# Half of an image's copy out of PSUM moves from VectorE to ScalarE, in three of four chunks

### What is the reference?

```python
# conv half, on xn = layernorm(x)
x_proj = xn @ w_in + b_in
x1 = gelu(layernorm(depthwise3x3(xn) + dw_bias) * ln_gamma + ln_beta)
offset = x1 @ w_off + b_off                    # 8 groups x 9 taps x (x, y)
mask   = softmax(x1 @ w_mask + b_mask, over the 9 taps)
samp   = bilinear_gather(pad(x_proj), pixel + tap + offset)
x = x + sum_over_taps(samp * mask) @ w_out + b_out
# expert half, on t = layernorm(x)
w = top_2(softmax(x @ Wr + br)), normalised to sum 1
h_e = gelu((t * ln_g[e] + ln_b[e]) @ W1[e] + b1[e])
x = x + sum_over_top_2(w_e * (h_e @ W2[e] + b2[e]))
```

### What was edited?

VectorE's `image_out` is gone. ScalarE's `image_out` takes a list of images, and a second place in the tables says where it copies image 1: at place 20 in the first body, 23 in the second, and 21 in the third, the numbers that VectorE's table had. The two copies of 64 x 480 values are the same. Image 1 of the first chunk was already copied by ScalarE, ahead of the bodies.

```diff
-ACT_FIRST = {..., "image_out": 15.5, ...}     DVE_FIRST = {..., "image_out": 20, ...}
+ACT_FIRST = {..., 'image_out': [15.5, 20], ...}
-ACT_SECOND = {..., "image_out": 22.5, ...}    DVE_SECOND = {..., "image_out": 23, ...}
+ACT_SECOND = {..., 'image_out': [22.5, 23], ...}
-ACT_THIRD = {..., "image_out": 16.5, ...}     DVE_THIRD = {..., "image_out": 21, ...}
+ACT_THIRD = {..., 'image_out': [16.5, 21], ...}
...
-            def image_out(a):                                  # VectorE
-                dve.wait_ge(s_vps, 2 * a + 2)
-                if a == 1:
-                    dve.wait_ge(s_vz_rest, 16)
-                for g in range(2):
-                    ins = dve.tensor_copy(
-                        v[g * KC:(g + 1) * KC, 2 * a + 1, :, :, :, :, :].rearrange("p v q c g l -> p (v q c) g l")[:, :, g, :],
-                        image_ps(a, 1)[g * KC:(g + 1) * KC, 0:LOC * 3 * QC].rearrange("p (l n) -> p n l", l=LOC))
-                ins.then_inc(s_vd, 1)
...
-                        if n == at["image_out"]:               # VectorE's body
-                            image_out(j + 1)
...
-            def image_out(a, images=range(1)):                 # ScalarE
+            def image_out(a, images):
...
-                        if n == at["image_out"]:               # ScalarE's body
-                            image_out(j + 1)
+                        for i in range(2):
+                            if n == at["image_out"][i]:
+                                image_out(j + 1, range(i, i + 1))
```

More of the change, by code:

```diff
@@ L64 @@
             [17, 17.5, 20.5, 21, 21, 22.5, 25, 30], "outputs_t": [29.5, 30], "b2": 0, "first_table": 17.5}
[L65 to L75, removed]
+ACT_FIRST = {'pad_image': 6.5, 'project_high': 10, 'image_out': [15.5, 20], 'conv_gelu': 23.5, 'tap_exp': 34.5, 'distances': [31, 31, 31, 31, 31], 'samples_out': 10, 'zn_out': 14.5, 'router_exp': 26, 'hidden': [35.5, 35.5, 35.5, 35.5, 35.5, 35.5, 35.5, 35.5, 35.5, 35.5, 35.5, 35.5, 35.5, 35.5, 35.5, 35.5], 'outputs_out': [25.5, 5], 'first_exp': 14.5, 'first_distances': [6.5, 10, 10, 10, 10], 'w1_high': [1.5, 12.5, 27, 30.5]}
@@ new lines @@
+DVE_FIRST = {'input_stats': 0.5, 'input_norm': 3.5, 'input_low': 7.5, 'conv_stats': 15, 'project_low': 10.5, 'conv_norm': 22, 'positions': [24.5, 25.5, 25], 'rows': [27.5, 27.5, 29, 32], 'edges': 27, 'hats': 32.5, 'tap_weights': [34.5, 35.5], 'lane_sum': [16.5, 16.5, 24, 24, 33, 35, 3, 5], 'residual': 10, 'inner_norm': 32.5, 'zn_low': 17, 'route': [18, 23, 25.5], 'expert_weights': 26, 'b2': 0, 'bias_rows': 35, 'router_parts': 23, 'w1_low': [14.5, 23, 35.5, 35.5], 'outputs_in': [30.5, 26.5],  'first_logits': 5.5, 'first_rows': [2.5, 4, 4, 11, 12], 'first_edges': 5, 'first_hats': 8.5, 'first_weights': [14.5, 15]}
@@ L84 @@
             "outputs_t": [35.5, 35.5], "b2": 9.5}
[L85 to L100, removed]
+ACT_SECOND = {'pad_image': 9.5, 'project_high': 18, 'image_out': [22.5, 23], 'conv_gelu': 26, 'tap_exp': 28, 'distances': [30, 32.5, 32.5, 32.5, 32.5], 'samples_out': 11.5, 'zn_out': 20.5, 'router_exp': 29, 'hidden': [22.5, 22.5, 24, 24.5, 27.5, 27.5, 29, 29.5, 31.5, 32, 32, 33, 34, 34, 34.5, 34.5], 'outputs_out': [34, 34, 34.5, 35]}
@@ new lines @@
+ACT_THIRD = {'pad_image': 10, 'project_high': 14, 'image_out': [16.5, 21], 'conv_gelu': 26.5, 'tap_exp': 28.5, 'distances': [29.5, 29.5, 31, 33, 33], 'samples_out': 7.5, 'zn_out': 18.5, 'router_exp': 29, 'hidden': [22.5, 22.5, 24.5, 24.5, 25, 25, 27, 28, 29, 29.5, 30, 31, 32, 32, 33, 33], 'outputs_out': [30, 34, 34.5, 34.5]}
+DVE_SECOND = {'input_stats': 3, 'input_norm': 4.5, 'input_low': 9, 'conv_stats': 21, 'project_low': 18, 'conv_norm': 24, 'positions': [26.5, 28.5, 27.5], 'rows': [28.5, 29, 29.5, 32], 'edges': 32, 'hats': 32, 'tap_weights': [32, 32], 'lane_sum': [14, 17, 24.5, 25.5, 34.5, 34.5, 4.5, 6], 'residual': 12, 'inner_norm': 15, 'zn_low': 20.5, 'route': [21.5, 21.5, 28], 'expert_weights': 29.5, 'b2': 8.5, 'bias_rows': 10, 'router_parts': 20, 'w1_low': [0.5, 7, 17, 17.5], 'outputs_in': [35, 35.5]}
@@ L101 @@
+DVE_THIRD = {'input_stats': 7, 'input_norm': 7, 'input_low': 9, 'conv_stats': 21, 'project_low': 13, 'conv_norm': 22, 'positions': [25.5, 27, 26.5], 'rows': [28.5, 28.5, 29, 29.5], 'edges': 28.5, 'hats': 32, 'tap_weights': [31.5, 32], 'lane_sum': [16, 18.5, 20, 24.5, 32.5, 33, 2.5, 4], 'residual': 12.5, 'inner_norm': 14, 'zn_low': 17.5, 'route': [21, 22, 28], 'expert_weights': 35, 'b2': 25.5, 'bias_rows': 5, 'router_parts': 0, 'w1_low': [4, 7, 9.5, 15.5], 'outputs_in': [35, 35.5]}
 POOL_SECOND = {"tap_tree": [13.5, 29.5, 31.5, 35], "combine": [35.5, 35.5], "conv_rstd": 29, "inner_rstd": 16, "input_rstd":
@@ L108 @@
            "half_experts_t": 70.5, "half_router": 71.5}
[L109 to L118, removed]
+ACT_LAST = {'pad_image': 0, 'project_high': 61, 'image_out': [0, 0], 'conv_gelu': 23, 'tap_exp': 0, 'distances': [18.5, 37.5, 38.5, 42.5, 57.5], 'samples_out': 18, 'zn_out': 40.5, 'hidden': [48, 50.5, 51.5, 51.5, 51.5, 54, 54, 55, 55, 55, 55, 57, 57.5, 57.5, 59.5, 60.5], 'outputs_out': [56, 71.5], 'half_samples_out': 63.5, 'half_zn_out': 69.5}
+DVE_LAST = {'input_stats': 70.5, 'input_norm': 42.5, 'input_low': 0, 'conv_stats': 29.5, 'project_low': 0, 'conv_norm': 26, 'positions': [32, 32.5, 35], 'rows': [35.5, 44.5, 45.5, 55], 'edges': 56.5, 'hats': 40.5, 'tap_weights': [56.5, 71.5], 'lane_sum': [0, 0, 2.5, 5, 7.5, 18.5, 8, 11], 'residual': 26, 'inner_norm': 32.5, 'zn_low': 44, 'route': [46, 47, 52], 'expert_weights': 55, 'b2': 40, 'bias_rows': 40.5, 'router_parts': 18.5, 'w1_low': [10.5, 18, 24.5, 32.5], 'outputs_in': [65, 71], 'half_residual': 64.5, 'half_inner_norm': 65, 'half_zn_low': 69, 'half_route': [70.5, 70.5, 70.5], 'half_expert_weights': 71.5, 'lane_sums': [19.5, 26.5, 37.5, 44, 52, 64, 70]}
 POOL_LAST = {"tap_tree": [2, 4, 9, 23, 25, 43.5, 63.5, 71.5], "combine": [71.5, 71.5], "conv_rstd": 62, "inner_rstd": 5.5,
```

### Where does the old version spend its time?

The page is one execution under the profiler, slowest core; times in us unless marked ns, Lnnn a source line. Parts: engine busy times, 40 slices in busy tenths (PEclk is TensorE's granted clock), DMA queues, the critical chain, the costliest instruction groups (busy, mean ns, idle before and its releaser), DMA issues.

```text
span 276.5 us, 8287 instructions
## 1 busy us (share of the span) xinstructions
PE 254.7 (92%) x3291; PEld 168.9 (61%) x3291; DVE 231.0 (84%) x728; ACT 192.2 (70%) x370; POOL 115.4 (42%) x122
## 2 busy tenths in 40 slices
PE   6998999797679999999998999999999899998894
PEld 2552567564446776754565776644888786875562
DVE  6988899999999999899898888899978971495464
ACT  3399787567865579799665677699675677743563
POOL 6110150452154414800587253300895784349440
PEclk9999999999999999999999999999999999999999
DMA  5920000000100000000000000000000000000000
GB/s 149 288 76 0 4 2 4 2 0 2 38 2 2 5 4 0 2 2 0 4 9 12 4 2 2 1 2 0 2 23 2 0 6 0 2 2 0 19 4 19
DMA packets 7188, 4.84 MB, mean 17 GB/s; under 512 B 5089, under 2 KB 6830, under 8 KB 7086
## 3 DMA queue, kind: packets, MB, share of 16 engines
q1 hardware_dynamic: 7150, 4.31, 6.2%
HBM read 2.04 MB, written 0.52 MB: 9 GB/s over the span
## 4 chain that ended last, share of the span: by engine, by line
PE 58%; DVE 26%; ACT 5%; POOL 4%; issue 4%; DMA 1%; SPq 0%; DVEq 0%; ACTq 0%; POOLq 0%
DVE prod L924 6%; PE m_ps L1759 5%; PE ga_ps L1664 5%; PE z_ps L1644 5%; PE ga_ps L1666 5%; PE ga_ps L1665 5%; PE z_ps L1630 5%; PE z_ps L1632 4%; PE m_ps L1737 3%; DVE samp L939 3%; PE m_ps L1738 2%; PE m_ps L1570 2%; PE m_ps L1776 2%; PE m_ps L1743 2%; PE m_ps L1745 2%
## 5 line engine op out<-in xcount | busy, mean ns | idle before, releaser
L1365 ACT ACTIVATE wk<-z_ps 128x512 int32<-128x512 f32 x108 | 64.6, 601 | 35.8 <-PE z_ps L1632 35.5
L1664 PE MATMUL ga_ps<-v_all,wk 128*128 128x80 f16 x576 | 76.8, 201 | 8.3 <-DVE prod L924 8.2
L1664 PEld LDWEIGHTS ga_ps<-v_all,wk 128*128 128x128 f16 x576 | 56.4, 99 | 35.8 <-ACT wk L1365 17.5
L1666 PE MATMUL ga_ps<-v_all,wk 128*128 128x80 f16 x576 | 76.7, 202 | 0.0
L1665 PE MATMUL ga_ps<-v_all,wk 128*128 128x80 f16 x576 | 76.7, 201 | 0.0
L924 DVE TENSOR_TENSOR prod<-ga_ps,wx 128x480 f32<-128x480 f32 x96 | 61.5, 651 | 15.6 <-PE ga_ps L1666 14.7
L593 POOL TENSOR_TENSOR prod<-prod 128x960 f32<-128x960 f32 (+1 forms) x20 | 37.0, 1850 | 73.2 <-DVE prod L924 73.2
L1665 PEld LDWEIGHTS ga_ps<-v_all,wk 128*128 128x128 f16 x576 | 57.2, 99 | 5.6
L1666 PEld LDWEIGHTS ga_ps<-v_all,wk 128*128 128x128 f16 x576 | 57.4, 100 | 0.0
L1396 ACT ACTIVATE h_all<-m_ps 128x512 f32<-128x512 f32 x64 | 36.6, 614 | 9.5 <-PE m_ps L1745 7.9
L1630 PE MATMUL z_ps<-tab,sel_hi 128*128 128x512 f16 x108 | 41.3, 382 | 1.9 <-ACT tab L1357 1.9
(11 more groups left out here) (281 smaller groups left out, 550.1 us busy)
## 6 DMA issues: line engine op xcount, KB each, us to landing
v_all<-still SPq DMA_DIRECT2D x1, 1440.0 KB, 8.7
h_all<-in_W SPq DMA_DIRECT2D x1, 512.0 KB
w_s<-in_W SPq DMA_DIRECT2D x1, 512.0 KB
x_tok<-in_x SPq DMA_DIRECT2D x1, 384.0 KB, 6.1
out_dram<-x_tok SPq DMA_DIRECT2D x6, 64.0 KB, 1.6
w_high<-w_high SPq DMA_DIRECT2D x1, 256.0 KB, 2.9
const<-in_table SPq DMA_DIRECT2D x1, 218.0 KB, 2.7
vec<-in_vectors SPq DMA_DIRECT2D x1, 132.5 KB
```

The lines of the kernel that those rows point to most:

```text
L1365: act.activation(wk[n % WR][:], z_ps[use % 2][:], ACT.Relu, scale=HIGH_UNIT * FINE / Z_UNIT).then_inc(s_wk, 1)
L1664: pe.matmul(to, w_h, high, start=True, stop=False)
L1666: ins = pe.matmul(to, w_l, step, start=False, stop=True)
```

### How long did it take before?

| what | value |
|---|---|
| time, median of 3 runs | 278.4 us (278.27 to 279.72) |
| the profiled execution's own time | 278.52 us |
| its span, first to last instruction | 276.5 us |
| busy: TensorE matmul / VectorE / ScalarE / GpSimd | 254.7 / 231.0 / 192.2 / 115.4 us |
| granted TensorE clock | 1.00 over the span |
| image halves copied by ScalarE (line 1326) | 10 copies, median 671 ns |
| image halves copied by VectorE (line 767) | 6 copies, median 671 ns |
| 40 to 85 us of the span (45 us), busy TensorE / VectorE / ScalarE | 36.9 / 43.8 / 32.5 us |
| 100 to 130 us (30 us), the same | 30.0 / 28.2 / 26.4 us |
| 160 to 190 us (30 us), the same | 29.8 / 26.5 / 24.4 us |

### Faster or slower?

Run time went up by 0.64%.

The change made the kernel a little slower: 280.43 us (280.33 to 280.67, 7 runs) against 278.5 us (278.27 to 279.72, 7 runs), ratio 1.0064 with a 95% interval of 1.005 to 1.0078. A few executions of some of these kernels take 1.3 to 1.6 us longer than the rest, where a clock was read at a mean granted clock of 0.988; they are not taken out of the ratio, which by the two medians alone is 1.0069.

A forecast was written before the change was run, and what follows sets the result against it. VectorE was taken to bound the first body, TensorE, fed in order by ScalarE, the second and third. Terms -1.2 + 0.9 + 1.3 = +1.0 us, a little taken off, gave 279.1 us, range 277.2 to 280.6.

The forecast's parts named there:

- within 0.5%: Whole kernel: time within 0.5% of before, chance 0.53; slower by over 0.5% had 0.32, faster by over 0.5% 0.15.
- Body two, forecast 0.9 us lost: Second body: copies of 1.36 us ahead of the hidden units make TensorE stand for about 0.9 us.
- Body three, forecast 1.3 us lost: Third body: ScalarE waits for image 1, then copies; unit 22 comes late, about 1.0 us lost, plus some 0.3 us.
- the extra 0.3 us for the hidden units behind: Third body: some 0.3 us more lost as ScalarE works off the hidden units held up behind unit 22.
- Body one, forecast 1.2 us gained: First body: VectorE's copies, 1.26 us, leave the chain and ScalarE has room, so it ends about 1.2 us sooner.
- Part of a stall may fall into later waits: Whole kernel: a little taken off the +1.0 us sum, as part of a stall may fall into TensorE's later waits.
- The rival priced at 276.9 us: Later two bodies: spare buffers absorb ScalarE's backlog, leaving body one's 1.2 us and a little VectorE relief; no separate chance given.

### Why was the prediction right in direction and wrong in a step?

The likeliest time given was 279.1 us, 0.7 us over before, with a range of 277.2 to 280.6; it took 280.43 us, 1.9 us over and 0.17 us under the end of the range. Slower was the right side, but "within 0.5%" was held likelier than what came.

**The main cause.** A body is the work on one chunk of 512 pixels. A unit is a set of selection weights that ScalarE copies out for TensorE's gather; a hidden unit is a Gelu by which ScalarE empties a bank that TensorE needs for the next expert product. In bodies two and three TensorE sets the time, and ScalarE works down its list in order. With the copy of image 1 ahead of work that TensorE wants at once, TensorE stood 1.0 us for a hidden unit in body two and 1.1 us for weight unit 22 in body three; by the start of the same units in both traces the two bodies lost 1.18 and 1.16 us. With the copies put at later places (after unit 25 and after unit 23, the work the same) the kernel took 279.03 us in place of 280.43, against 278.38 before. With the copies cut to 5 elements at the old places it took 278.31 us.

**Body two, forecast 0.9 us lost: the mechanism was right, the size 0.28 us short.** The step was that the copy pushes the hidden units back by 1.36 us and an expert product waits for the first. The product began at 111.57 us in place of 110.79, although all ran 0.27 us early by then, and 1.18 us were lost. The forecast had left out the start after a wait: 0.14 us passed between the hidden unit's end and the product, and that first product held the chain for 0.38 us in place of 0.22.

**Body three, forecast 1.3 us lost: the mechanism was right, the size 0.14 us over.** ScalarE is told to copy at place 21 what TensorE writes at place 22.5; VectorE, with the same number, had reached its copy at 167.29 us, when the image had been written since 166.42. ScalarE stood 2.0 us (forecast: 164.46 to 166.42), and unit 22 was out at 169.34, with the 0.91 us taken off by which everything then ran late 168.4, as forecast. The run with the wait kept and the copy cut lost 0.16 us there, so the wait alone does not do it; the 2.0 us of standing and the 1.33 us of copying ahead of the same unit do. TensorE's idle time of 1.1 us is nearly all of the 1.16 lost; of the extra 0.3 us for the hidden units behind, little came.

**Body one, forecast 1.2 us gained: the step that failed.** The prediction said that the chain lies on VectorE there, that its 1.26 us of copying come off it, "so the first body should end about 1.2 us sooner". It ended 0.20 us sooner. The first half of the step, that ScalarE has room for the copy, held: with 5 elements copied in place of 480 per partition in each half, the gain was the same 0.20 us. What failed is the size: a chain through VectorE says that VectorE ended last at each step, not by how much. TensorE stood close behind. In the trace after, VectorE waits 0.78 us for the next gathered bank where the copy had been, so that its product begins 0.60 us sooner than before and not 1.26; later it waits once more, for the offsets product, and is then 0.28 us ahead (both with the 0.07 us by which the traces differed already). The offsets product hangs on a unit's weights, a Gelu table load of 1.28 us, and the Gelu. The trace before had the warning: VectorE's product behind the copy did not wait, but the last gather matmul for its bank had started at 55.85 us and lasted 0.20, and the product began at 56.62, so TensorE was only 0.57 us ahead of it. Nor was TensorE free to be earlier: with two banks for the gather it had stood 0.81 us until VectorE's own product freed this one, and filled it from 54.80 to 56.05 us. With the Gelu table loaded early in ScalarE's idle time, body one gained 0.36 us in place of 0.20, so the load was a part of that second chain and not the whole. What body one would gain with that bank filled sooner as well wasn't tried. The Trainium skill, "ScalarE: Activation LUTs", section "What ACT_TABLE_LOAD costs", gives 1283 ns for the load, which agrees with the 1.28 us here, and 2.66 us in all with a drain; here the eviction ahead of the load ended at 57.93 us and the Gelu behind it started at 59.24, 1.31 us in all, and the measurement decides. The Trainium skill, "Perfetto Trace Analysis", section "Optimizing Scalar/DVE Operations", says that offloading some work to ScalarE may make sense where VectorE is saturated. VectorE was busy 43.8 of 45 us around body one, and the traces agree only as far as 0.20 us gained in body one for 1.36 us moved.

**"Part of a stall may fall into later waits": wrong.** I took 0.3 us off the sum for this. The difference between the traces is the same 2.06 to 2.09 us from 180 us to the end.

With the first body at its measured -0.20, the sum as argued gives -0.2 + 0.9 + 1.3 = +2.0 us, against 1.9 by the times and 2.14 by the traces. A part of that nearness is luck: 0.9 was 0.28 short and 1.3 was 0.14 over. The rival priced at 276.9 us, in which spare buffers absorb ScalarE's backlog, did not come: they hid nearly all of 2.0 us of standing in body three where the copy was cut to 5 elements (0.16 us lost), but not standing and copy together.

### What carries over to other kernels?

A chain of waits that lies on one engine gives the most that relief there can bring, not what it will bring: before pricing it, look at how long the next engine's result had been ready when it was taken, at each step that follows, and at whether that engine had itself been waiting for a bank that the relieved one frees. When work moves to an engine that others feed from, its place in that engine's list has to be chosen anew; a number that was right for an engine that runs some units behind can lie ahead of the producer on one that runs level with it. In a stretch where the new engine feeds the bottleneck, ask of each item right behind the moved one when it is wanted, and put the moved one where the next wanted item is latest; here the one other pair of places that was tried gave back 1.3 of the 1.9 us.

### What did the runs show of the hardware that had not been expected?

TensorE's granted clock can fall for some 3 us in a single-core kernel, and what that costs depends on where it falls. In the profiled execution of the kernel with only body one changed it fell after a stretch in which TensorE was busy 0.72 of 2 us. Windows of that kernel (busy us of each engine, then the granted clock), and of the kernel before over the same stretch:

```profile
147.00:149.00 2.00, 0.72 (x11) 0.23 (x7) 2.00 (x2) 0.60 (x1) 1.92 (x2) 1.00 0.02 4
149.00:151.00 2.00, 1.94 (x18) 1.50 (x19) 1.57 (x4) 0.58 (x1) 1.59 (x2) 0.60 0.00 0
151.00:153.00 2.00, 2.00 (x19) 1.29 (x18) 1.43 (x4) 0.60 (x1) 0.00 (x0) 0.55 0.00 0
153.00:155.00 2.00, 2.00 (x30) 1.13 (x29) 1.42 (x6) 1.19 (x2) 0.00 (x0) 1.00 0.00 0
```

```profile
145.00:150.00 5.00, 3.65 (x45) 2.55 (x41) 4.02 (x10) 2.45 (x5) 4.24 (x4) 1.00 0.07 16
150.00:155.00 5.00, 5.00 (x86) 3.31 (x85) 4.40 (x17) 2.98 (x6) 1.12 (x3) 1.00 0.01 2
```

A granted clock near 0.5 is the lower of the two levels, 1.2 GHz in place of 2.4. TensorE set the time there, and ScalarE's units, against the same units in the kernel before, went from 0.37 us early to 1.10 us late, 1.47 us lost; this execution took 279.37 us, and the median of this kernel is 277.98. The kernel before did much the same there and kept its clock, so what decides is not shown. In the kernel after the clock fell in body one:

```profile
72.00:74.00 2.00, 2.00 (x22) 1.45 (x21) 1.86 (x6) 0.79 (x2) 0.00 (x0) 0.50 0.00 0
74.00:76.00 2.00, 1.70 (x27) 1.26 (x24) 2.00 (x4) 1.97 (x3) 0.97 (x1) 0.87 0.00 0
```

There VectorE set the time, and it cost nothing: ScalarE's units ran up to 0.96 us late at 75 us, and were 0.26 us early again at 85 us. Body one gained 0.20 us in this kernel, and the same 0.20 us in the kernel that copied 5 elements there, where the clock did not fall.
